# New orders for TensorE and ScalarE, and new PSUM banks, in a kernel whose schedule is written out by hand

## What was changed

The operations stay as they are, except that the tensor list has 18 fills instead of 21. The tensor and the scalar list stand in a new order, and all jobs get new banks. The lists of DVE (`vector`) and POOL (`gpsimd`) are not changed.

```diff
--- before.py
+++ after.py
@@ -107,26 +107,25 @@
 
 
 ORDERS = {
-    "tensor": """A1a.0 A2d.0 A1b.0 W.0 W.1 A3a.0 A3b.0 A3c.0 A4.0 W.2 W.3 F5a.0 A1a.1 F5c.0 NS.0 F6a.0 F6b.0 W.4 W.5
-        F6c.0 F7a.0 F7b.0 F8a.0 A1b.1 F8b.0 F9b.0 A2d.1 F9a.0 F9c.0 A3a.1 A3b.1 W.6 A3c.1 A4.1 W.7 W.8 F8c.0
-        F9d.0 W.9 F10a.0 F10b.0 F11a.0 F11t.0 F5a.1 F11b.0 F11c.0 A1a.2 F5c.1 F12.0 N0a.0 F6a.1 N0h.0 F6b.1
-        N0b.0 F6c.1 N0c.0 N0d.0 N0f.0 N0g.0 N0e.0 F7a.1 F7b.1 F8a.1 F8b.1 F9b.1 A1b.2 F9a.1 F8c.1 F9c.1 A2d.2
-        A3a.2 A3b.2 F9d.1 A3c.2 F10a.1 F10b.1 A4.2 F11a.1 F11t.1 F5a.2 F11b.1 F11c.1 N3a.0 N4.0 F12.1 F5c.2
-        N0a.1 N0h.1 F6a.2 A1a.3 F6b.2 N0b.1 F6c.2 N0c.1 N0d.1 N5a.0 F7a.2 N0f.1 N0e.1 F7b.2 N5b.0 F8a.2 A1b.3
-        F8b.2 F9b.2 F9a.2 A2d.3 F9c.2 N6a.0 N0g.1 F8c.2 F9d.2 A3a.3 F10a.2 A3b.3 F10b.2 A3c.3 F11a.2 N4.1 A4.3
-        W.10 F11t.2 W.11 F5a.3 F11b.2 N6b.0 F11c.2 N3a.1 F5c.3 F12.2 N0a.2 N0h.2 F6a.3 F6b.3 N0b.2 F6c.3 N0c.2
-        N0f.2 N5a.1 N5b.1 F7a.3 N0d.2 F7b.3 N0e.2 N0g.2 F8a.3 F8b.3 F9b.3 F9a.3 F9c.3 F8c.3 N6a.1 F9d.3 F10a.3
-        F10b.3 F11a.3 N6b.1 F11t.3 W.12 W.13 F11b.3 F11c.3 W.14 N3a.2 F12.3 N0a.3 N0h.3 N0b.3 N4.2 N0c.3 N0d.3
-        N5a.2 N0f.3 N0e.3 W.15 N5b.2 N0g.3 W.16 N6a.2 W.17 N4.3 N6b.2 N3a.3 N3h.3 N5a.3 W.18 N5b.3 W.19 W.20
-        N6a.3 N6b.3""".split(),
-    "scalar": """A0b.0 A1a.0 A2c.0 A2d.0 A3a.0 A3b.0 A1b.0 A3c.0 A4.0 A0b.1 F5b.0 A1a.1 F5c.0 F6b.0 F7a.0 F7b.0 F8a.0
-        A2c.1 F8b.0 A2d.1 A1b.1 F9a.0 A3a.1 A3b.1 A3c.1 F8c.0 A4.1 F10a.0 F10b.0 F11t.0 A0b.2 F11b.0 F5b.1 F12.0
-        F5c.1 N0a.0 F6b.1 A1a.2 N0h.0 N0b.0 N0c.0 N0d.0 F7a.1 F7b.1 N0e.0 F8a.1 F8b.1 A2c.2 N2p.0 A1b.2 F9a.1
-        A2d.2 A3a.2 A3b.2 A3c.2 N2q.0 F8c.1 F10a.1 F10b.1 A4.2 F11t.1 F11b.1 N3a.0 F5b.2 F12.1 N4.0 F5c.2 N0a.1
-        N0h.1 A0b.3 A1a.3 F6b.2 N0b.1 N0c.1 F7a.2 N0d.1 N0e.1 F7b.2 F8a.2 A2c.3 F8b.2 N2p.1 F9a.2 A1b.3 N6a.0
-        A2d.3 A3a.3 F8c.2 F10a.2 A3b.3 F10b.2 N2q.1 A3c.3 F11t.2 A4.3 F11b.2 F5b.3 N3a.1 F12.2 F5c.3 N0a.2 N0h.2
-        N4.1 F6b.3 N0b.2 N0c.2 F7a.3 N0d.2 F7b.3 N0e.2 F8a.3 F8b.3 N2p.2 F9a.3 F10a.3 N2q.2 F8c.3 N6a.1 F10b.3
-        F11t.3 F11b.3 N3a.2 F12.3 N0a.3 N0h.3 N0b.3 N0c.3 N0d.3 N4.2 N0e.3 N2p.3 N2q.3 N6a.2 N4.3 N3a.3 N3h.3
+    "tensor": """A1a.0 A2d.0 W.0 A1b.0 W.1 W.2 W.3 A3a.0 A3b.0 A3c.0 A4.0 W.4 F5a.0 A1a.1 NS.0 F5c.0 F6a.0 F6b.0 F6c.0
+        F7a.0 F7b.0 F8a.0 A1b.1 F8b.0 A2d.1 F9b.0 F9a.0 F9c.0 W.5 A3a.1 F8c.0 A3b.1 A3c.1 A4.1 W.6 W.7 F9d.0
+        F10a.0 W.8 F10b.0 F11a.0 F11t.0 F5a.1 F11b.0 F11c.0 A1a.2 F5c.1 F12.0 N0a.0 F6a.1 N0h.0 F6b.1 N0b.0
+        F6c.1 N0c.0 N0f.0 N0d.0 N4.0 N0e.0 F7a.1 F7b.1 A1b.2 N0g.0 F8a.1 F8b.1 F9b.1 F9a.1 F8c.1 F9c.1 A2d.2
+        F9d.1 A3a.2 A3b.2 A3c.2 F10a.1 A4.2 F10b.1 F11a.1 W.9 F11t.1 F5a.2 F11b.1 F11c.1 N3a.0 F5c.2 F12.1 N0a.1
+        F6a.2 N0h.1 A1a.3 F6b.2 N0b.1 F6c.2 N0c.1 N0d.1 N0f.1 N5a.0 F7a.2 N0e.1 F7b.2 N5b.0 F8a.2 A1b.3 F8b.2
+        A2d.3 F9b.2 F9a.2 F9c.2 N0g.1 N6a.0 F8c.2 A3a.3 F9d.2 F10a.2 N4.1 F10b.2 A3b.3 F11a.2 A3c.3 A4.3 F11t.2
+        F5a.3 F11b.2 N6b.0 W.10 F11c.2 N3a.1 F5c.3 F12.2 N0a.2 N0h.2 F6a.3 F6b.3 N0b.2 F6c.3 N0c.2 N0f.2 N5a.1
+        N5b.1 F7a.3 N0d.2 F7b.3 N0e.2 N0g.2 F8a.3 F8b.3 F9b.3 F9a.3 F9c.3 N4.2 N6a.1 F8c.3 F9d.3 F10a.3 F10b.3
+        F11a.3 N6b.1 F11t.3 W.11 W.12 F11b.3 F11c.3 W.13 N3a.2 W.14 W.15 F12.3 N0a.3 N0h.3 N4.3 N0b.3 N0c.3
+        N5a.2 N0d.3 N0f.3 N0e.3 N5b.2 N0g.3 W.16 N6a.2 N6b.2 N3a.3 N3h.3 N5a.3 N5b.3 W.17 N6a.3 N6b.3""".split(),
+    "scalar": """A0b.0 A1a.0 A2c.0 A2d.0 A1b.0 A3a.0 A3b.0 A3c.0 A4.0 A0b.1 F5b.0 A1a.1 F5c.0 F6b.0 F7a.0 F7b.0 F8a.0
+        A2c.1 F8b.0 A2d.1 F9a.0 A3a.1 A3b.1 A3c.1 A4.1 F8c.0 A1b.1 F10a.0 F10b.0 F11t.0 A0b.2 F11b.0 F5b.1 F12.0
+        F5c.1 N0a.0 N0h.0 F6b.1 N0b.0 N0c.0 A1a.2 N0d.0 F7a.1 N0e.0 F7b.1 F8a.1 F8b.1 A2c.2 N2p.0 N4.0 F9a.1
+        A2d.2 A1b.2 A3a.2 A3b.2 N2q.0 F8c.1 A3c.2 F10a.1 F10b.1 A4.2 F11t.1 F11b.1 N3a.0 F5b.2 F12.1 F5c.2 N0a.1
+        A0b.3 N0h.1 F6b.2 N0b.1 A1a.3 N0c.1 N0d.1 F7a.2 N0e.1 F7b.2 F8a.2 A2c.3 F8b.2 N2p.1 A2d.3 F9a.2 A1b.3
+        F8c.2 A3a.3 N6a.0 F10a.2 F10b.2 N2q.1 A3b.3 F11t.2 A3c.3 A4.3 F11b.2 F5b.3 N3a.1 F12.2 F5c.3 N0a.2 N0h.2
+        N4.1 F6b.3 N0b.2 N0c.2 F7a.3 N0d.2 F7b.3 N0e.2 F8a.3 N2p.2 F8b.3 F9a.3 N4.2 F10a.3 F10b.3 N6a.1 N2q.2
+        F8c.3 F11t.3 F11b.3 N3a.2 F12.3 N0a.3 N0h.3 N0b.3 N0c.3 N0d.3 N0e.3 N4.3 N2p.3 N6a.2 N2q.3 N3a.3 N3h.3
         N6a.3""".split(),
     "vector": """A0a.0 A2c.0 A3a.0 NB.0 A0a.1 F5a.0 NS.0 F6a.0 F6c.0 F7b.0 A2c.1 F8b.0 F9b.0 F9a.0 F9c.0 F9d.0 A0a.2
         F11a.0 F5a.1 F11c.0 N0a.0 F6a.1 N0b.0 N0h.0 F6c.1 N0d.0 N1_0.0 N1_1.0 N1_2.0 N0f.0 F7b.1 N1_3.0 A2c.2
@@ -155,10 +154,10 @@
     return out
 
 
-BANKS = """01234560124536012453601245360242513460460251304625130462513620423643501643250254
-         31025624310502431502463150246315023105463210632150463201643215430213564216035462
-         10354621035421042351405230165201436501423601415236041520415236041526304512605312
-         45032614502"""
+BANKS = """01234560123456012345016234501234503121114501342650134265013654253623462354012054
+         16541063541002354120365412054123605230641352605426130541302516024165403216542130
+         65421065421065406215041624531645023145062345051623402516025160251346205143621430
+         24132605412"""
 
 
 def place_jobs():
```

## The computation

```
x = conv_attention(x)      # layernorm, q; depthwise 7x7 conv of q, stride 2, gelu, tanh offsets;
                           # bilinear sampling of x at 64 points; 8-head softmax attention on them;
                           # output projection, residual, layernorm, gelu MLP, residual
t = tokens(x)
t = t + attn(layernorm(t)) # q, k, v; 16 segments per sequence; a query takes the 4 segments whose
                           # mean key scores best, and attends to them
t = t + ffn(layernorm(t))  # product-key experts: 8 heads; the 16 best of 64 keys in each of two halves,
                           # then the 16 best of their sums; softmax weights; index = sum of the two
                           # key indices; gelu(t . down[index]) * weight, times up[index], summed
```

## Where the time went without the edit

| | |
|---|---|
| median of 3 runs | 451.67 us (449.9 to 452.0) |
| profiled execution | 449.87 us, of which the span from the first to the last instruction is 447.8 us |
| mean granted TensorE clock | 0.701 of full speed |
| PE busy | 308.1 us (69%) |
| DVE busy | 358.4 us (80%) |
| ACT busy | 140.7 us (31%) |
| POOL busy | 217.9 us (49%) |
| chain that ended last | DVE 55%, PE 23%, POOL 9%, issue 6%, ACT 6% |

### Profiler output for the unedited kernel

The page is one execution under the profiler, slowest core; times in us unless marked ns, Lnnn a source line. Parts: engine busy times, 40 slices in busy tenths (PEclk is TensorE's granted clock), DMA queues, the critical chain, the costliest instruction groups (busy, mean ns, idle before and its releaser), DMA issues.

```text
span 447.8 us, 7841 instructions
## 1 busy us (share of the span) xinstructions
PE 308.1 (69%) x2275; PEld 225.2 (50%) x2275; DVE 358.4 (80%) x2163; ACT 140.7 (31%) x324; POOL 217.9 (49%) x411
## 2 busy tenths in 40 slices
PE   2096558788119576799978778996556769850497
PEld 1044235456016344498855457974323359730494
DVE  1848238238999989799999979999997899999930
ACT  2125231655213147523224373033042241041000
POOL 6319932227935387796244937312073532085700
PEclk9997566898655678865685986568659576566556
DMA  6000000000000000000000000000000000000000
GB/s 222 0 0 1 1 1 0 1 1 1 1 1 0 1 2 1 1 1 1 2 1 1 1 13 1 2 0 3 1 1 12 0 1 2 2 0 12 2 1 12
DMA packets 1634, 3.50 MB, mean 8 GB/s; under 512 B 180, under 2 KB 1205, under 8 KB 1592
## 3 DMA queue, kind: packets, MB, share of 16 engines
q1 hardware_dynamic: 1592, 3.01, 1.9%
HBM read 2.49 MB, written 0.52 MB: 7 GB/s over the span
## 4 chain that ended last, share of the span: by engine, by line
DVE 55%; PE 23%; POOL 9%; issue 6%; ACT 6%; DMA 1%; DVEq 0%; ACTq 0%; POOLq 0%
PE bank L876 6%; DVE Sx L1363 5%; DVE i L1369 5%; DVE i L1370 5%; DVE cands L1419 4%; DVE onehot L494 4%; DVE vraw L1366 3%; DVE vraw L1360 3%; DVE segmax L1244 3%; DVE c L1416 3%; PE bank L540 2%; PE bank L550 2%; DVE masked L1426 2%; PE bank L783 2%; ACT hat L914 2%
## 5 line engine op out<-in xcount | busy, mean ns | idle before, releaser
L876 PEld LDWEIGHTS bank<-weights,onehot 108*128 108x128 f16 x1024 | 69.0, 178 | 3.1 <-DVE onehot L494 1.5
L876 PE MATMUL bank<-weights,onehot 108*128 108x16 f16 x1024 | 69.0, 216 | 1.9 <-DVE onehot L494 1.4
L1644 POOL TENSOR_TENSOR inv<-nrm,mhalf 128x16 f32<-128x16 f32 x8 | 23.4, 2925 | 35.8 <-DVE nrm L1376 35.8
L458 POOL TENSOR_TENSOR taps<-qpad,wa 128x128 f32<-128x128 f32 x96 | 36.0, 427 | 2.0 <-ACT qpad L929 1.9
L540 PE MATMUL bank<-wa,hat 128*128 128x128 f32 x24 | 6.7, 371 | 32.9 <-ACT hat L914 32.9
L1557 POOL TENSOR_TENSOR rstd<-veps,mhalf 128x2 f32<-128x2 f32 x16 | 11.7, 731 | 34.6 <-DVE veps L1166 34.3
L1370 DVE FIND_INDEX8 i<-vraw,Sx 128x8 uint16<-128x64 f32 x128 | 28.0, 219 | 0.0
L1369 DVE FIND_INDEX8 i<-vraw,S 128x8 uint16<-128x64 f32 x128 | 28.0, 218 | 0.0
L1363 DVE MATCH_REPLACE8 Sx<-vraw,S 128x64 f32<-128x64 f32 x128 | 25.1, 209 | 0.0
L803 PE MATMUL bank<-KB,qsT 128*128 128x256 f32 x64 | 24.9, 558 | 0.2 <-issue 0.2
L494 DVE TENSOR_SCALAR onehot<-eT 108x512 f16<-108x512 uint16 x84 | 24.4, 366 | 0.0
(11 more groups left out here) (228 smaller groups left out, 811.5 us busy)
## 6 DMA issues: line engine op xcount, KB each, us to landing
wa<-wa_dram SPq DMA_DIRECT2D x1, 747.5 KB, 4.9
wb<-wb_dram SPq DMA_DIRECT2D x1, 707.0 KB, 5.2
x_sb<-x_dram SPq DMA_DIRECT2D x4, 128.0 KB, 4.0
out_dram<-eT SPq DMA_DIRECT2D x4, 128.0 KB, 1.7
onehot<-ws_dram SPq DMA_DIRECT2D x1, 448.0 KB, 5.9
bq_row<-rows_dram SPq DMA_DIRECT2D x1, 0.5 KB
onehot<-rows_dram SPq DMA_DIRECT2D x1, 13.5 KB
```

The lines of the kernel that those rows point to most:

```text
L458: ins = eng.tensor_tensor(tv[:, :, :, ky, kx:kx + n], q, dw[:, ky, kx:kx + n].unsqueeze(1).unsqueeze(1).broadcast_to([P, G8, G8, n]), ALU. ...
L876: last = mm(o[:, g * 16:g * 16 + 16], OHv[:, c * NT + t, g], Rv[:, c, t, g, s], start=(c == 0 and s == 0), stop=(c == NCH - 1 and s == 1))
L1644: g_.tensor_tensor(inv[:, n], nrm[:, n], mhalf[:, 0:2 * H], ALU.pow).then_inc(inv_ready, 1)
```

## Expected

DVE was taken to bound the kernel, nearly always busy between 106 and 421, so only its waits could shrink. The terms summed to −3.8 us: 449.87 to 446.1 for the profiled execution, 447.9 on the median's scale, range 444.5 to 452.0.

## Timing with the edit

Change in run time: -0.76%.

The changed kernel took 447.41 us in the median of 14 runs (445.65 to 449.99), the kernel before 451.08 in 14 runs beside it: a ratio of 0.9924, 95% interval 0.9906 to 0.9943, or −3.4 us. The forecast of 447.9 and its range hold. The two profiled executions differ a little less: 446.69 us (span 444.7) against 449.87.

The account below looks back on a forecast made before the run.

Parts of the forecast that it names:

- First image, +0.25: First image: two more fills ahead of A3a.0 and two fewer ahead of F6c.0, net +0.25 us, bounds −0.4 and +1.1.
- F9d.0 and F10, −0.9: First image, F9d.0 to F11a.0: shorter wait for F9d.0, then a gain if PE reaches 2.4 GHz by F10a.0; −0.9 us taken.
- the bound of +1.0: At F11a.0 of the first image: if PE stays at 1.2 GHz through F10a.0 and F10b.0, +1.0 us.
- the low-clock rival: Rival: clock stays low in the first layer, +3.4 us, 453.3 beside 449.87, 455.1 on the median's scale; chance 0.08.
- N0h.0, −0.55: At N0h.0's squares on ACT, now ahead of A1a.2's copies: DVE's wait of 1.02 goes, half returns; −0.55 us, bounds −1.0 and 0.
- 106 to 170, +0.15: Between 106 and 170: F10b.1 waits for A4.2's own wait on ACT, DVE hardly feels it; +0.15 us, bounds 0 and +0.8.
- 185 to 207, −0.45: At 185 to 193: A0b.3 comes 1.0 earlier on GpSimd, half passes to DVE's root waits; −0.45 us, bounds −1.0 and 0.
- 250 to 262, +0.3: Between 250 and 262: A4.3 comes 0.1 to 0.5 later, delaying GpSimd and DVE's eT; +0.3 us, bounds 0 and +0.9.
- 343 to 354, −0.9: Ahead of F12.3: two fills hold the clock, so N0a.3 and N0h.3 take 1.12 instead of 2.08; −0.9 us, otherwise 0.
- End, −1.7: At the end: no fill ahead of N5b.3 and one instead of two ahead of N6a.3; −1.7 us, bounds −1.3 and −1.8.
- Table loads, 0: On ACT: 17 table loads instead of 14, 1.28 us each, covered by waits, so 0 for the total.
- the front pays for itself: Rival, no change: fills cost +1.1, F10 gives nothing or loses, clock at 347 falls as before; −0.9 us, 450.8; chance 0.22.

## Afterwards

### Why the forecast held, point by point

The sum of −3.8 came out as −3.2 between the profiled executions and −3.4 by the ratio. Several of its terms did not. (One slip of arithmetic: the bounds on the good side add up to −7.2, not to the −6.5 of the prediction; the forecast does not use it.)

- **First image, +0.25.** The prediction took one price of +0.9 for the two more fills. The price has two values. In the nine traced kernels with these fills A0a.1 was within 0.15 of its old place in six and 1.5 to 1.6 later in three. Where the clock rose at 25 to 26, under the fills, the four sampling matmuls took 0.65 (1.12 where it rose only at 34) and repaid all of it:
```profile
26.67 0.65 PE L586 MATMUL bank<-x_sb,WTs 128*64 128x128 f32 x4 [0.37 <-ACT WTs L948]
```
```profile
26.95 1.12 PE L586 MATMUL bank<-x_sb,WTs 128*64 128x128 f32 x4 [0.37 <-ACT WTs L948]
```
(first the changed kernel, second it without the fills ahead of F12.3, the same list up to there.) In the profiled execution after, the first image is 1.06 ahead at F7b.0. That is the best of the nine, which lie between there and +0.5: the term of +0.25 is inside that spread, and one trace does not show it wrong. That GpSimd passes only part of F6c.0's gain was right.
- **F9d.0 and F10, −0.9: the step that failed.** The wait at F9d.0 fell to 1.21, as far as was said, but the stretch gave it all back: from −1.06 at F7b.0 to −0.04 at F11a.0. The prediction leaned to a clock that rises before F10a.0, because a run of fills stands ahead. It rose at 83.8, behind F10a.0's start at 78.56 (in the kernel before at 81.1, with F10a.0 begun at 80.17); the bound of +1.0 was the case, and L736 at 1.2 GHz was the sign named for it. It is not one execution's luck: in all eight traces with the change's fills in this stretch (new order or old, the fill W.8 in either place) the rise came at 83.8 or later and F11a.0 waited 8.8 to 9.0; in all six with the fills of before it came at 76.3 to 82.1 and the wait was 6.9 to 7.5. Which of these fills does it was not tried; W.8 ahead of F10a.0 or behind it does not. It is the low-clock rival in small; its large form, 91 to 108 at half clock, did not come (granted 1.00 there).
- **N0h.0, −0.55:** −0.66. Right, the half that returned included.
- **106 to 170, +0.15: wrong in mechanism, too small.** +0.79, its upper bound, from F11a.1's wait of 1.70. The prediction had F10b.1 wait for A4.2's own wait on ACT. F10b.1 does start 1.0 later behind F10a.1, but it does so with A4.2 behind it too: what it waits for are the new banks, which the prediction gave no price. F10a.1 itself starts 0.4 later though DVE was 0.7 ahead by then; with the order put back it starts with DVE's shift again. The rest is the half clock, to 165.7.
- **185 to 207, −0.45:** −1.07, but not for the reason given. GpSimd's A0b.3 started earlier and was slowed beside DVE's masks, so DVE's waits for the roots stayed (0.74 and 0.91). The gain came behind them, at F6c.2 (0.3) and the first sorting (0.6), where the sum has no term. It goes with the clock, which rose at 189.6 after and at 193.8 before, so that the key scores N0c.1 took little over half, first before, then after:
```profile
190.48 3.52 PE L803 MATMUL bank<-KB,qsT 128*128 128x256 f32 x8
```
```profile
190.36 1.99 PE L802 MATMUL bank<-KB,qsT 128*128 128x256 f32 x8
```
In all eight traces with the new order these scores ran at 2.4 GHz and DVE gained 0.4 to 1.3 here; in the five of the old order in which they ran at 1.2 GHz it gained nothing, in the sixth, at 2.4 GHz, 0.1. A1a.3's new place on ACT is not the cause in the profiled pair: F6b.2's copy came later than before (188.68 for 187.33). Why the rise comes earlier with the new order was not tried.
- **250 to 262, +0.3:** −0.1 in the profiled execution, −0.6 to +0.3 in the seven others with the changed order. Behind it stood something that the sum has no term for: in four of the seven the clock was at half when N0a.2 and N0h.2 ran, DVE waited there and at F6a.3, and 1.4 to 2.8 were lost by 285.
- **343 to 354, −0.9: right in mechanism, too small.** The trace of two executions shows −1.10. By the ratios the two fills are worth 2.0 alone and 3.6 in the changed kernel. What goes beyond the 1.1 is, as far as the traces show it, the root of N0h.3. Where the clock was at half in the stages before it, it starts 0.44 ahead of DVE's masks and in six of seven such traces was held until they ended; with the clock at full it starts 0.68 ahead and was held in none of seven. A held root cost 0.95 to 1.8 in the four traces in which the gathers stood in front of N0f.3. The kernel before was profiled in the one of these seven in which the root got through, which may be part of why that execution lay 1.2 below the median of 14 runs. No row of it showed the other outcome.
- **End, −1.7:** −1.0 in the profiled execution after, −1.3 to −1.4 in eight other traces with the same end. W.18's 0.8 is all there. The fill ahead of N6a.3 brought its start 0.7 forward, and the half clock in N6a.3 (3.77 for 3.64) and N6b.3 (0.69 for 0.44) took 0.4 back.
- **Table loads, 0:** right. Three more, no DVE wait near 405.

So the total was right by luck, in that errors nearly cancelled: in the profiled executions the first image gave 1.3 more than its term, 185 to 207 gave 0.6, 250 to 262 0.4 and 343 to 354 0.2 more, while F10 lost 1.9, F11a.1 0.6 and the end 0.7 against theirs. Of the rivals, "the front pays for itself" had F10 right (it lost) and the clock at 347 wrong.

What stays open: which of the fills puts the rise of the clock behind F10; what decides whether a root that starts 0.44 ahead of the masks gets through; and why the new order gained 1.5 with the fills of before but nothing with the fills of after less the two ahead of F12.3. The different waits at F11a.0 account for 1.3 of that in the traces; no run separated it, and none tried the new banks apart from the new order.

### What to carry to other kernels

A warming fill is worth what the clock does with it. At A0a.1 that came in two values here, 0 and 1.6 us, rather than a mean; one trace shows one of them, so look at the same stage in several executions before pricing a fill. When banks are dealt out anew, ask for each result which earlier result must be read out first. Where two engines' work can fall together, ask what happens if one is held to the end of the other, and let nothing urgent be queued behind the work that waits for the held engine: here one block of gathers two places too early cost 3.9 us. In this kernel work of GpSimd belongs beside DVE's sorting (7.1 us with and without it), and not beside its masks (5.75 us alone, 8.99 with it).

### What the hardware showed

DVE's 28 masks take 5.75 us alone and 8.99 beside GpSimd's four. In the single records of the changed kernel 20 of them last 0.27 to 0.30 and 8 last 0.69, two for each of GpSimd's masks, which take 1.65 to 1.76 each instead of 1.49 to 1.51 alone. So side by side the two need 9.0, and one after the other 5.75 + 6.16 = 11.9, of which GpSimd's part was free beside the sorting. A GpSimd operation of 128 x 8 numbers that had begun 0.44 us ahead of DVE's masks was, in six of seven traces, held through all 28 of them (6.2 us), not through one. Begun 0.68 ahead it was not held in any of seven, though it had not finished either and ran on for about 1.0 beside the masks.

The Trainium skill (SBUF — State Buffer, Who interferes with whom) says that the two engines share a pair of ports; that DVE takes it in its two-port modes, which a tensor_scalar like these masks can enter; that whichever issues first then has it for its whole instruction, and that the other is blocked. No run shows in which mode the masks ran. The held root and the 0.69 masks agree in kind. The traces differ in extent: the holding went on over 28 instructions of DVE, and with GpSimd first DVE lost 3.24 us to 7.1 us of GpSimd's masks, not all of it.
